# APPNP propagation on one core: GpSimd waits for each group of gathered rows, and the groups are spread wider in the plan

## The chip, the cores and the metric

One core of a Trainium2 chip. The metric is the device time of one execution in microseconds; three runs of the kernel before gave 5177.24 us as their median (5175.8 to 5197.89).

## The reference

Four graph layers run one after the other on 6250 nodes of 128 features and 100000 edges, sorted by destination. Each adds its result to the nodes after a layer norm and a relu: a mean over neighbours with a spectral part (layer 0), a relational convolution (layer 1), an attention layer with a feed-forward part (layer 2), and ten steps of personalised propagation (layer 3). The change touches layer 3 alone. Cut to what matters:

```python
def step(xk, _):
    msg = norm[:, None] * xk[src]
    agg = jax.ops.segment_sum(msg, dst, num_segments=n_nodes)
    return ((1.0 - ALPHA) * agg + ALPHA * h, None)
xK, _ = jax.lax.scan(step, x, None, length=10)
out = jax.nn.relu(xK)
```

`src` and `dst` hold the edges and a loop from each node to itself; `norm` is made of the degrees. Every step reads what the step before it wrote, at every node.

## The kernel before, in words

The nodes lie in 49 tiles of 128 (`NT`). In layer 3 the sum over the edges is made in two ways. For the first 40 destination tiles (`DENSE`) it is a product with a dense adjacency matrix in 8-bit floats, built in layer 0 and kept in device memory. For the last 9 (`POOLED`) it is made from the edges themselves: 145 tiles of 128 edges each, in 37 groups of four (`EG`, `EGROUPS`; the last group has one tile).

**Dense part.** The 40 tiles are 10 chunks of four. For a chunk TensorE multiplies each of the 49 source tiles, as two 16-bit halves, with a 128x512 piece of the adjacency (L1950): 98 products a chunk, 980 a step. SyncE loads the adjacency in three pieces per chunk (L734) into a ring of four, a new one whenever TensorE has used one up. ScalarE copies a chunk's sums (L1438), TensorE turns them with four transposes (L1962), VectorE adds the node's own share (L2847), ScalarE and VectorE make the two halves of the new value (L1429, L2825), and SyncE stores the chunk to `table` or `x_spill`, by turns from step to step (L762).

**Edge part.** GpSimd gathers, for each edge tile, the 128 source rows from the table that the step before has stored, with an indirect DMA (L1003): 128 rows of 512 bytes into `y_rows`, a ring of five groups (`ERING`), each with a semaphore of its own (`y_in`). It may write a group's place again when TensorE has used it (`edge_used`). Before the first group of a step it waits until all nodes of the step before are stored (`y_out0`, `y_out1`). VectorE makes one-hot rows of the destinations (L2835, "hots"), and TensorE multiplies them with the gathered rows (L1980, "edges"), one product per edge tile and destination tile it can touch. When a destination tile has all its edges, VectorE finishes it ("pooled", L2860 and L2863) and SyncE stores it.

**Order.** TensorE, VectorE, ScalarE and SyncE all walk one list, `plan`, each taking its own kinds of entry. An entry has a due time in units, one unit being one dense product; a step is `LONG` = 980 units. Each engine runs its entries strictly in that order, so that an entry that waits holds up all behind it. The due times are fixed by four constants (L48): a chunk's turn comes 10 units after its last product, its store 26 units after, and the first group of edges 64 units into the step with the others `EDGE_GAP` = 20 units apart:

```python
for g in range(EGROUPS):
    plan.append((base + EDGE_LAG + EDGE_GAP * g, 2, "edges", step, g, 0))
    plan.append((base + EDGE_LAG + EDGE_GAP * g - 5 * EDGE_GAP // 2, 5, "hots", step, g, 0))
for i in range(DENSE, NT):
    plan.append((base + EDGE_LAG + EDGE_GAP * pooled_group(i), 3, "pooled", step, i, 0))
    plan.append((base + EDGE_LAG + EDGE_GAP * pooled_group(i) + STORE_LAG - TURN_LAG, 4, "store", step, i, i + 1))
```

The last group (g = 36) is thus due at unit 64 + 20 x 36 = 784. GpSimd does not walk the plan: it runs through the groups as fast as its waits let it. TensorE waits for a group with the count that the change now lets GpSimd wait for as well:

```python
pe.wait_ge(y_in[r], step * row_loads[r] + y_in_before[r]
           + 16 * sum(group_size(q) for q in range(r, g + 1, ERING)))
```

Of the kernel before, what the change touches and what calls it, by code (L numbers as in the profile page):

```python
# [43 lines left out]
EG, ERING, EHOT = 4, 5, 4  # L44
AS_KEPT_FIRST = 4
ADJ_PITCH = 1 << 13
CHUNKS = (DENSE + CHUNK - 1) // CHUNK
TURN_LAG, STORE_LAG, EDGE_LAG, EDGE_GAP = 10, 26, 64, 20  # L48
SCALE = 1024.0

BD, BK = 5, 26
# [37 lines left out]
def build(nc, t, out):  # L89
    ctx = ExitStack()  # L90
    with ctx:
# [23 lines left out]
        def sem(name):  # L115
            name = one_branch.get(name, name)
            if name not in names:
                names[name] = ctx.enter_context(nc.semaphore(name))
            return names[name]
# [30 lines left out]
        def nodes(v):  # L150
            return v[:, 0:NP].rearrange("p (t f) -> p t f", f=D)
# [249 lines left out]
        def group_size(g):  # L401
            return min(EG, EDGE_TILES - g * EG)

        row_loads = [16 * sum(group_size(g) for g in range(r, EGROUPS, ERING)) for r in range(ERING)]
# [78 lines left out]
        y_in = [node_part[k] for k in range(4)] + [sem("first_in0")]  # L483
        y_in_before = [16 * sum(min(CB, TILES - q * CB) for q in range(r, BATCHES, RGROUPS)) for r in range(4)] \
            + [16 * len(range(0, ABATCHES, 3))]

        def settle(eng):

            eng.sem_inc(sem("settled"), 1)
# [359 lines left out]
        def _(pool):  # L849
# [67 lines left out]
            def node_rows(rows_ap, to_v, done=None):  # L917
                for n in range(NT):
                    pool.indirect_dma_start(
                        out=to_v[:, n, :], out_offset=None, in_=rows_ap,  # L920
                        in_offset=bass.IndirectOffsetOnAxis(ap=row_i[:, n:n + 1], axis=0)
                    ).then_inc(done or node_part[n // T7], 16)

            def wait_runs(passes):
                for k in range(2):
                    pool.wait_ge(stored[k], passes * (16 * (NG // 2)) + 16)
                    settle(pool)

            def after_l0(b):
                if b == 0:  # L930
                    relations()
                    attention()
                    after_l2(0)
                    return
                wait_runs(1)
                pool.wait_ge(sem("row_starts"), 1)
                node_rows(runs, nodes(C))
                for k in range(2):
                    pool.wait_ge(sem(f"rel_stored{k}"), 16 * ((NT + 1 - k) // 2))
                sweep(b, rel_table, rel_i)  # L940
                wait_runs(b + 1)
                node_rows(runs, nodes(C))
                after_l1(2)
# [29 lines left out]
            def after_l1(b):  # L973
                pool.wait_ge(sem("row_starts"), 1)
                pool.wait_ge(sem("seeds_zero"), 32)
                pool.wait_ge(sem("scores_ready"), 2)
                for n in range(NT):
                    pool.indirect_dma_start(
                        out=seeds, out_offset=bass.IndirectOffsetOnAxis(ap=seed_i[:, n:n + 1], axis=0),
                        in_=scores[:, n, :], in_offset=None, bounds_check=EP - 1, oob_is_err=False  # L980
                    ).then_inc(sem("seeded"), 16)
                pool.wait_ge(sem("gat_stored"), 16 * (PTN + 1))
                pool.wait_ge(summed, b * NG * GT + CREDIT_SUM)
                sweep(b, gat_table, src_i, keep=True)
                for u in range(SLOTS):
                    pool.wait_ge(gathered[u], (b + 1) * (NG // SLOTS) * 16 * GT)
                wait_runs(b + 1)
                node_rows(runs2, Dw[:, :].rearrange("p (t f) -> p t f", f=WL2))
                after_l2(b)

            def after_l2(b):
                if b == 0:
                    pool.sem_inc(sem("edge_used"), ERING - AS_KEPT_FIRST)
                    def two_steps(pairs):
                        for half in range(2):
                            pool.wait_ge(sem(f"y_out{half}"), pairs * (16 * STORES) + (16 * STORES if half else 16 * PTN))
                            settle(pool)
                            for g in range(EGROUPS):
                                pool.wait_ge(sem("edge_used"), pairs * (2 * EGROUPS) + (half * EGROUPS + g + 1))
                                settle(pool)  # L1000
                                for k in range(group_size(g)):
                                    tile = edge_first + g * EG + k
                                    pool.indirect_dma_start(  # L1003
                                        out=y_rows[:, g % ERING, k, :], out_offset=None, in_=(table, x_spill)[half],
                                        in_offset=bass.IndirectOffsetOnAxis(ap=src_i[:, tile:tile + 1], axis=0)
                                    ).then_inc(y_in[g % ERING], 16)

                    for pairs in range(STEPS // 2 - 1):
                        two_steps(pairs)
                    two_steps(STEPS // 2 - 1)  # L1010
                if b:
                    with pool.Fori(0, STEPS) as s:
                        pool.wait_ge(sem("y_stored"), s * 16 + 16)
                        settle(pool)
                        sweep(s + 3, table, src_i)
                        wait_runs(s + 4)
                        node_rows(runs, nodes(Db), sem("nodes3"))
# [16 lines left out]
            for x in range(EDGE_TILES):  # L1034
                g = x // EG0
# [2020 lines left out]
```

## Time and profile before

| what | value |
|---|---|
| median of three runs | 5177.24 us |
| the profiled execution | 5189.88 us |
| its span, first to last instruction | 5188.1 us |
| mean granted share of TensorE's clock | 0.916 |
| layer 3, first gather of its first step to the end | 2764.1 to 5188.1 us |

The span is one execution seen by the profiler; the execution's own time is 1.8 us longer. Times in the trace count from the span's start. PE is TensorE's matmul, PEld its weight load, DVE VectorE, ACT ScalarE, POOL GpSimd and SP SyncE; a name with q is the engine's sequencer. A line such as L1003 is a line of the kernel. "Idle before" is the time an engine stood still before the instructions of a group, and the name behind the arrow is what ended it; "issue" is time in which it waited for nothing that the profile shows. A DMA named in a chain runs from the start of the instruction that issued it to its landing.

### The profile page before, as it was taken

How to read it: one execution, taken by the hardware profiler on the slowest of the kernel's cores; microseconds unless marked ns; L12 is line 12 of the kernel's file. 1: busy time of each engine (PE TensorE's matmuls, PEld its weight loads, DVE VectorE, ACT ScalarE, POOL GpSimd, SP SyncE). 2: the span in 40 equal slices, each digit the busy share in tenths (PEclk: the TensorE clock that was granted, in tenths of full speed). 3: DMA queues.
4: the chain of work that ended last, by engine and by line, in shares of the span. 5: the costliest groups of instructions: out<-in, count | busy, mean ns of one | idle time of the engine just before them, and what ended most of it. 6: DMA issues, size and time to landing. Idle time of an engine off the chain costs nothing.

```text
span 5188.1 us, 68624 instructions
## 1 busy us (share of the span) xinstructions
PE 4359.7 (84%) x24174; PEld 2785.9 (54%) x24174; DVE 2617.1 (50%) x8500; ACT 1031.0 (20%) x2920; POOL 3164.6 (61%) x3205
## 2 busy tenths in 40 slices
PE   3788588999984665666667999999999999999999
PEld 2666466666664555555544544444454545454444
DVE  7889645565554677777884222323232323222232
ACT  5777511111111011112241000000000000000001
POOL 2665177777776777777725564747474747465564
PEclk9999789999996666688688999999999999999999
DMA  5222222222223334433315665656565656565564
GB/s 143 95 97 96 84 69 70 66 71 70 71 70 74 96 96 95 97 94 91 89 35 188 189 189 177 194 181 192 177 196 177 197 178 190 180 193 185 183 190 143
DMA packets 454494, 682.92 MB, mean 132 GB/s; under 512 B 89794, under 2 KB 235880, under 8 KB 454129
## 3 DMA queue, kind: packets, MB, share of 16 engines
q1 hardware_dynamic: 346116, 463.55, 28.6%
q0 software_dynamic: 101664, 211.69, 16.2%
q8 instruction: 198, 3.24, 0.3%
q10 hardware_dynamic: 6364, 3.20, 0.2%
q14 instruction: 152, 1.24, 0.1%
HBM read 595.40 MB, written 83.11 MB: 131 GB/s over the span
## 4 chain that ended last, share of the span: by engine, by line
PE 32%; POOL 12%; DVE 6%; issue 5%; DMA 4%; ACT 1%; POOLq 0%; DVEq 0%
PE ps L1950 25%; POOL arena L1003 10%; PE pt L1980 3%; POOL E L968 2%; DMA arena<-x_spill,src_i 2%; DMA arena<-table,src_i 1%; DVE B L2479 1%; PE ps L1774 1%; PE ps L1962 1%; DVE arena L2521 1%; PE pt L1782 1%; PE pt L1791 1%; PE ps L1901 0%; DVE arena L2502 0%; DVE bn_st L2149 0%
## 5 line engine op out<-in xcount | busy, mean ns | idle before, releaser
L1950 PE MATMUL ps<-arena,E 128*128 128x512 fp8e4 x4900 | 1097.4, 379 | 29.6 <-DVEq L2807 29.6
L1950 PE MATMUL ps<-arena,A 128*128 128x512 fp8e4 x4900 | 1095.7, 379 | 0.0
L1003 POOL DMA_INDIRECT arena<-table,src_i x725 | 695.0, 959 | 585.3 <-DMA table<-E 365.9
L1003 POOL DMA_INDIRECT arena<-x_spill,src_i x725 | 694.4, 958 | 517.0 <-DMA x_spill<-A 297.5
L953 POOL DMA_INDIRECT arena<-table,src_i x782 | 741.3, 948 | 357.5 <-issue 235.4
L968 POOL DMA_INDIRECT E<-gat_table,src_i x782 | 763.3, 976 | 270.8 <-issue 234.7
L1697 PE MATMUL ps<-E,arena 128*128 128x352 f32 (+22 forms) x2932 | 733.7, 401 | 121.8 <-DMA arena<-table,src_i 113.5
L1950 PEld LDWEIGHTS ps<-arena,E 128*128 128x128 f16 x4900 | 479.9, 98 | 560.2 <-issue 32.2
L1950 PEld LDWEIGHTS ps<-arena,A 128*128 128x128 f16 x4900 | 479.3, 98 | 529.2
L1697 PEld LDWEIGHTS ps<-E,arena 128*128 128x128 f32 x2932 | 488.5, 200 | 294.2 <-DMA arena<-table,src_i 137.5
L2847 DVE SCALAR_TENSOR_TENSOR C<-ps,sc_b,scores 128x128 f32<-128x128 f32 x400 | 112.7, 345 | 819.9 <-PE ps L1962 818.8
L2399 DVE SCALAR_TENSOR_TENSOR E<-arena,pt 128x512 f32<-128x512 bf16 (+5 forms) x782 | 478.4, 675 | 23.9 <-PE ps L1697 23.2
L1774 PE MATMUL ps<-arena,B 128*128 128x144 f32 x2244 | 478.1, 364 | 0.0
L1774 PEld LDWEIGHTS ps<-arena,B 128*128 128x128 f32 x2244 | 391.8, 240 | 8.1 <-issue 6.0
L1038 POOL DMA_INDIRECT A<-first_rows,src_i x145 | 248.6, 1714 | 184.0 <-PE pt L2018 88.8
L2860 DVE SCALAR_TENSOR_TENSOR scores<-pt,sc_b,scores 128x128 f32<-128x128 f32 x90 | 31.6, 351 | 600.4 <-PE pt L1980 600.1
L1507 ACT ACTIVATE E<-ps 128x490 fp8e4<-128x490 f32 (+1 forms) x520 | 307.2, 596 | 104.0 <-PE ps L2034 100.3
L1822 PE MATMUL pt<-ident,E 128*128 128x128 f32 x56 | 25.1, 448 | 350.0 <-ACT E L1237 350.0
L2043 PE MATMUL pt<-arena,E 128*128 128x258 f16 x1960 | 305.2, 276 | 1.4 <-ACT E L1507 1.3
L1438 ACT ACTIVATE O<-ps 128x512 f32<-128x512 f32 x100 | 59.7, 597 | 1122.2 <-PE ps L1950 1121.8
L2975 DVE TENSOR_SCALAR O<-arena 128x245 bf16<-128x245 bf16 x1040 | 242.2, 314 | 49.2 <-PE ps L2034 48.9
L2479 DVE TENSOR_SCALAR B<-w_gat,dst_f 128x256 f32<-128x256 bf16 x784 | 245.0, 381 | 0.0
(351 smaller groups left out, 4764.8 us busy)
## 6 DMA issues: line engine op xcount, KB each, us to landing
arena<-adj SPq DMA_DIRECT2D x200, 1024.0 KB, 5.4
arena<-adj SPq DMA_DIRECT2D x100, 1088.0 KB, 5.7
adj<-E SPq DMA_DIRECT2D x40, 784.0 KB, 3.4
O<-dst_rows SPq DMA_DIRECT2D x112, 224.0 KB, 3.4
arena<-table,src_i POOLq DMA_INDIRECT x1507
x_spill<-A SPq DMA_DIRECT2D x50, 256.0 KB
E<-gat_table,src_i POOLq DMA_INDIRECT x782, 2.6
E<-in_etype SPq DMA_DIRECT2D x781, 16.0 KB
```

What stands on the lines that cost most here:

```text
L953: pool.indirect_dma_start(out=rows_ring[:, k % RING, :], out_offset=None, in_=table, in_offset=bass.IndirectOffsetOnAxis(ap=src_i[:, k:k + ...
L968: pool.indirect_dma_start(out=att_rows[:, b % 3 * AB + at, :], out_offset=None, in_=gat_table, in_offset=bass.IndirectOffsetOnAxis(ap=src_ ...
L1003: pool.indirect_dma_start(out=y_rows[:, g % ERING, k, :], out_offset=None, in_=(table, x_spill)[half], in_offset=bass.IndirectOffsetOnAxis ...
L1038: pool.indirect_dma_start(out=rows0[:, x % (2 * EG0), :], out_offset=None, in_=first_rows, in_offset=bass.IndirectOffsetOnAxis(ap=src_i[:, ...
L1507: act.activation(made[:, i % MADE, :, 2 * BD * q:2 * BD * q + w], ps[pair % 4][:, 0:w * NT].rearrange("p (d j) -> p j d", j=NT), ACT.Copy, ...
L1697: mm = pe.matmul(ps[m % 4][:, (lo - WD * m) * BASES:(hi - WD * m) * BASES], rows_ring[:, k % RING, :], m_ring[:, k % MS, lo - first_dst(k) ...
L1774: mm = pe.matmul(ps[i % 2][:, 0:WL2], edge_hot[:, (2 * b + half) % 3, k % AH, i % 2 * P:(i % 2 + 1) * P], weighted_rows[:, b % 2, k, :], s ...
L1950: mm = pe.matmul(chunk_banks[n % 2][:, 0:len(some) * P], y[:, i, h * D:(h + 1) * D], adj_ring[:, piece % ADJ_RING, 0:len(some), at:at + P] ...
L2043: mm = pe.matmul(bank0_of(m)[:, 0:2 * LO], made[:, m % MADE, j, :], y16[:, j, :], start=(j == 0), stop=(j == NT - 1))
L2399: dve.scalar_tensor_tensor(m_ring[:, k % MS, w, :], bc(iota_h[:, w], BASES), dst_rel[:, k:k + 1], row_bc(made_c[:, c % 2, at, :], w.stop - ...
L2479: a = dve.tensor_scalar(edge_hot[:, g % 3, k, :], iota_y, dst_f[:, g * AH + k:g * AH + k + 1], None, ALU.is_equal)
L2975: dve.tensor_scalar(hot_code[:, g % HOT, 0:BW], iota_w[:, 0:BW], slot_c[:, g // P, g % P:g % P + 1], None, ALU.is_equal).then_inc(sem("hot ...
```

## The change

The groups of edges are planned 25 units apart instead of 20, so that the last is due at unit 964 instead of 784, with its one-hots, its pooled tiles and their stores moved accordingly. And GpSimd, behind the gathers of each group, waits until the group's rows have landed, by the count that TensorE waits for, before it goes on to the next group.

```diff
-TURN_LAG, STORE_LAG, EDGE_LAG, EDGE_GAP = 10, 26, 64, 20
+TURN_LAG, STORE_LAG, EDGE_LAG, EDGE_GAP = 10, 26, 64, 25
...
                                         in_offset=bass.IndirectOffsetOnAxis(ap=src_i[:, tile:tile + 1], axis=0)
                                     ).then_inc(y_in[g % ERING], 16)
+                                pool.wait_ge(y_in[g % ERING], y_in_before[g % ERING] + (2 * pairs + half) * row_loads[g % ERING]
+                                             + 16 * sum(group_size(q) for q in range(g % ERING, g + 1, ERING)))
```

## Rows read from the trace of the kernel before

**Rows 1.** The page: busy tenths of TensorE and GpSimd in 40 slices.

```profile
PE   3788588999984665666667999999999999999999
...
POOL 2665177777776777777725564747474747465564
```

**Rows 2.** Busy time by engine in one stretch, all ten steps of layer 3.

```profile
core 0: us, PE busy (x) PEld busy (x) DVE busy (x) ACT busy (x) POOL busy (x), PEclk, DMA share, GB/s
2764.00:5184.00 2420.00, 2375.20 (x12083) 1183.35 (x12080) 704.34 (x2995) 198.72 (x590) 1389.43 (x1450) 1.00 0.60 184
```

**Rows 3.** The chain of waits at a step's end: start us, us, what.

```profile
3677.63 0.44 PE pt L1980 x4
...
3685.08 21.15 PE ps L1950 x98
...
3727.82 0.45 PE ps L1962 x4
...
3730.33 2.28 DMA table<-E
...
3733.48 0.94 POOL arena L1003
```

**Rows 4.** Groups by line in layer 3, then line L1980's instructions and waits.

```profile
L1003 POOL DMA_INDIRECT arena<-table,src_i x725 | 695.0, 959 | 585.3 <-DMA table<-E 365.9 <-issue 210.0 <-PE pt L1980 9.4
...
L1980 PE MATMUL pt<-arena,rows x1170: 272/273/284, 2776.6 to 5135.7; 128*128 128x256 f16 x195
...
L1980 PE MATMUL pt<-arena,rel_i x360: 272/273/284, 2786.1 to 5126.5; 128*128 128x256 f16 x180
...
L1980 PE MATMUL pt<-arena,weight_e x360: 272/273/283, 2791.3 to 5131.3; 128*128 128x256 f16 x180
...
  DMA arena<-x_spill,src_i: 64.2, 76
  DMA arena<-table,src_i: 53.3, 64
```

**Rows 5.** Instructions in order of time: start us, us, engine, line, [idle before].

```profile
3491.44 0.94 POOL L1003 DMA_INDIRECT arena<-x_spill,src_i  x1 [58.96 <-DMA x_spill<-A]
3492.69 0.94 POOL L1003 DMA_INDIRECT arena<-x_spill,src_i  x1 [0.30 <-issue]
...
3495.19 0.94 POOL L1003 DMA_INDIRECT arena<-x_spill,src_i  x1 [0.30 <-issue]
...
3497.77 0.61 PE L1980 MATMUL pt<-arena,rows 128*128 128x256 f16 x4
...
3549.82 0.36 SPq L734 DMA_DIRECT2D arena<-adj  x1
...
3551.00 0.94 POOL L1003 DMA_INDIRECT arena<-x_spill,src_i  x1 [0.30 <-issue]
...
3556.10 0.61 PE L1980 MATMUL pt<-arena,weight_e 128*128 128x256 f16 x4 [0.69 <-DMA arena<-x_spill,src_i]
```

**Rows 6.** Who waited for whom in one step: us, times, longest.

```profile
POOL arena L1003 <- DMA x_spill<-A: 59.0, 1, 59.0
```

**Rows 7.** The chain through layer 3: middle, shortest and longest of 29 gathers.

```profile
3899.52 5.33 DMA arena<-table,src_i
...
4035.06 4.81 DMA arena<-x_spill,src_i
...
4368.16 6.92 DMA arena<-table,src_i
```

**Rows 8.** The adjacency loads' queue, same step: packets, MB, share of engines.

```profile
q1 hardware_dynamic: 22416, 35.33, 45.9%
```

**Rows 9.** Layer 1: TensorE's idle time before a product, and the stretch after it.

```profile
1115.46 3.58 PE L1697 MATMUL ps<-E,arena 128*128 128x224 f32 x8 [2.07 <-DMA arena<-table,src_i]
...
1115.70:1119.10 3.40, 3.40 (x10) 2.55 (x10) 0.00 (x0) 0.00 (x0) 2.49 (x4) 0.50 0.20 53
```

## The prediction, made before the change was run

> **What bounds the kernel now.** I read the page first: of 5188 us, the last 47% belongs to layer 3, where TensorE is busy nine tenths or more of every slice, while GpSimd is at five to seven tenths [rows 1]. The stretch table narrows it: over the 2420 us of layer 3 TensorE is busy 2375 us, at a granted clock of 1.00 [rows 2]. So layer 3 is TensorE's, and I next asked what one of its ten steps is made of. The chain of waits gives the unit: 98 dense products take 21.15 us, so one takes 0.2158 us, a turn of four transposes 0.45 us, four edge products 0.44 us [rows 3]. A step has 980 dense products, 10 turns and 189 edge products (1890 in all [rows 4]): 211.5 + 4.5 + 20.8 = 236.8 us of TensorE. The first gather of one step starts at 3491.44 us and of the next at 3733.48 [rows 3, 5]: a step lasts 242.0 us. Some 5.2 us a step are therefore lost to waits, and TensorE names gathered rows as their cause [rows 4].
>
> GpSimd is the second line to see. It issues 145 gathers a step, each 0.959 us with a gap of 0.30 us behind it [rows 4, 5]: 1.26 us apart, 5.0 us for a group of four, 182 us for a step. Then it sits idle 59.0 us until the stored nodes of the step have landed [rows 6]. It has slack over the step but hardly any inside it: 20 units of the plan are 20 x 0.2158 + 0.56 of edge products + 0.12 of turns = 5.0 us of TensorE, the same as GpSimd's pace. That is why a group whose landing meets other transfers stalls TensorE.
>
> What GpSimd does not do today is wait for a landing: the next gather starts 1.25 us after the last [rows 5], while the rows of the one before are still on their way. The change makes it wait.
>
> **The wait.** It stands behind the fourth gather of each group. Behind it on GpSimd's queue is the next group's first gather, and after the 37th group the wait for the stored nodes; TensorE's edge products wait for the gathers, and TensorE runs in order, so the dense products behind them wait too. A group's period on GpSimd becomes three issue pitches, plus the time from the start of the fourth gather to its landing, plus the time from the landing to the next start. The last is not in the trace for this wait; the nearest row is GpSimd's other wait for a transfer: the store ends at 3730.33 + 2.28 = 3732.61 and the gather starts at 3733.48, 0.87 us later [rows 3]. I take 0.87; the lower end is the 0.30 us between gathers that follow each other [rows 5].
>
> The landing is the term that matters. Lower end: the first group of a step, with no other gather queued before it, has its fourth gather at 3495.19 and TensorE released at 3497.77: 2.58 us [rows 5]. Upper end: the 29 groups of layer 3 that the chain of waits passes through took from 4.81 to 6.92 us, median 5.33 [rows 7]. These are late ones by choice, and what made them late stands beside one of them: a load of the adjacency issued at 3549.82, a gather at 3551.00, landed by 3556.10 [rows 5]. The loads' queue fills 45.9% of the transfer engines over a step [rows 8]. The same loads over a longer step fill less, 45.9% x 242 / 311 = 36%, and I take that as the share of groups that meet one: 0.36 x 5.33 + 0.64 x 2.58 = 3.57 us.
>
> The Trainium skill, "DMA: Bandwidth & Descriptors", section "Anatomy of one DMA — SWDGE (gpsimd) path", puts a transfer of this kind at about 2.0 us plus its bytes at 436 GB/s. For 65.5 KB that is an estimate of 2.15 us, with which the sum below would end at 5341 us; the 2.58 and 5.33 us of the rows are longer, and the rows decide.
>
> Period: 3 x 1.26 + 3.57 + 0.87 = **8.22 us**, against 5.0 now. No gather of the next group overlaps it.
>
> **The step.** GpSimd cannot start the next step before the last chunk of nodes is stored, so a step is 36 periods plus a tail: the last group's landing (one tile, taken as 3.57 us), its two edge products (0.22), the 26 units that the plan has between them and the last chunk's turn (964 to 990; 5.61), and from the turn's start to the next first gather 3733.48 - 3727.82 = 5.66 us [rows 3]. The tail is 15.06 us and the step 36 x 8.22 + 15.06 = **311.0 us**, 69.0 more than 242.0. TensorE's 236.8 us fit under it: between groups it has 25 units, 5.40 + 0.56 + 0.12 = 6.07 us, and waits 2.15 us.
>
> **The wider plan.** The gap of 25 moves the last group from unit 784 to 964 and costs no instruction. At the old gap the tail would have 206 units instead of 26, 38.9 us more in each step; so this half gives back more than a third of what the wait would cost, but not the wait. The one-hots that VectorE makes 62 units ahead instead of 50 need the group four before, planned 100 units earlier: covered, VectorE being busy 704 of 2420 us [rows 2]. The last single tile is stored at unit 980, still before the last chunk's 1006, so SyncE's queue, where adjacency loads stand behind stores, waits for nothing new. These I cost at nothing; if SyncE did block, the four pieces of its ring (some 130 units, 28 us) are the cover. The ring of gathered rows never fills, since GpSimd is behind.
>
> **Sum.** 10 x 69.0 = 690 us. The profiled execution took 5189.9 us (span 5188.1), 12.6 over the median of 5177.2; against its own time the result is 5880, against the median **5867 us**. About 0.5%, 26 us, is what a measurement of this kernel can tell.
>
> **Rivals.**
> *Short landings.* Loads and gathers no longer meet, as both follow TensorE: 0.87 + 3.75 + 2.58 = 7.20 us a group, tail 14.07, step 273.3, +313: 5490 us. With a wake-up of 0.30 it is 5285. Against it: a step still has 30 loads for 37 groups. Chance 0.13. On the other side, two groups in three meeting a load give a landing of 4.41, a period of 9.06 and 6178 us; all of them 6518.
>
> *The clock falls.* In layer 1 TensorE stood idle for 2.07 us before 1115.46, and from 1115.70 to 1119.10 the granted clock was 0.50, 1.2 GHz instead of 2.4 [rows 9]; in layer 3, with shorter waits, it never fell. Waits of 2.15 us before every group could bring this back. One such stretch takes 1.7 us of work from TensorE: 6.07 + 1.7 = 7.77 us, still under 8.22, so hidden. The point from which it decides is 2.15 us lost in a group. A stretch of twice the length in every group would give 9.47 us, a tail with its 26 units at half speed of 20.7, and +1196: 6373 us. Against it: a TensorE that has become the slower one has no idle time left. The Trainium skill, "TensorE: Matmul & The Clock Gate", section "Loop structure matters more than you think", warns of this pattern, a wait for a transfer before each burst of products running it cold; layer 1's row agrees. Chance 0.11.
>
> *Faster.* If the wait were met when it is reached, or a group's period stayed within TensorE's 6.07 us, the wider plan alone would count: the 5.2 us lost in a step go but for the first group's, about 1 us, and the time is 5177 - 42 = 5135. The point is a period of 6.30 us (242.0 = 36 x 6.30 + 15.06), which leaves 6.30 - 3.78 - 0.87 = 1.65 us for a landing whose shortest row is 2.58. TensorE's wait uses the same count and does stall on it, so the count is not met early. Chance 0.03.
>
> **Numbers.** The forecast has 0.72, the rivals 0.13, 0.11 and 0.03, and 0.01 is left for the rest. The range runs from the short landings, 5490, to two groups in three meeting a load, 6180. Of the signs, faster gets 0.02 and the same 0.01 from the last rival; all else is slower.
>
> **What would show it.** The profile after should have GpSimd idle about 3.5 us (3.57 + 0.87 - 0.96) before each group but the first of a step, 360 times, released by the gathered rows, and 0.30 us inside a group; TensorE waiting some 2 us before most groups, over 700 us in layer 3; steps near 311 us; and GpSimd's wait for stored nodes down from 59 us to about 11. A step below 280 says that landings are short, TensorE's clock under 0.9 in layer 3 that the clock did it, and a step under 242 that the wait does not bind.

## The result, and the profile after

Median of nine runs 5787.31 us (5775.71 to 5820.39), against 5188.09 us for ten runs of the kernel before: a ratio of 1.1168, 95% interval 1.1144 to 1.1193. The change makes the kernel slower by some 600 us; 5867 had been forecast, in a range from 5490 to 6180.

The page and the table of stretches after the change (layer 3 now runs from 2756 us on; they answer to [rows 1, 2]; the columns are those of rows 2):

```profile
PE   3888589998845566665888788888888888888888
...
POOL 2661577777767777771454444444445444444444
```

```profile
2756.00:5775.00 3019.00, 2565.53 (x12081) 1215.62 (x12079) 712.51 (x2995) 196.47 (x590) 1384.92 (x1450) 0.94 0.48 148
```

The clock granted to TensorE in layer 3 is 0.94 now, and it is busy 2566 of 3019 us: 453 us idle, where it was 45 before. GpSimd is as busy as before, 1385 us, spread over 600 us more. The chain of waits through layer 3 names the line that ended last:

```profile
by line: POOL arena L1003 30.3%; DMA arena<-x_spill,src_i 18.5%; DMA arena<-table,src_i 17.0%; issue 15.5%; PE ps L1952 13.6%; PE pt L1982 4.4%; PE ps L1964 0.3%; POOLq L489 0.2%; DVE C L2849 0.0%; DVE X L2823 0.0%; ACT O L1440 0.0%; DVEq L
```

The same view of the kernel before:

```profile
by line: PE ps L1950 54.4%; POOL arena L1003 22.0%; issue 8.1%; PE pt L1980 5.6%; DMA arena<-x_spill,src_i 3.6%; DMA arena<-table,src_i 2.9%; PE ps L1962 1.3%; DMA x_spill<-A 0.5%; DVE C L2847 0.5%; DMA table<-E 0.4%; DVE A L2825 0.2%; DVE 
```

TensorE's dense products held 54% of layer 3; now they hold 14% (a part of that in name only: where a wait of GpSimd is put under PE's name, as told below, the chain goes on along TensorE), and gathers being issued, gathers under way and the gaps and restarts between them hold four fifths. One group and the beginning of the next in that chain (start us, us, what):

```profile
3276.18 1.00 POOL arena L1003
...
3277.49 0.94 POOL arena L1003
...
3278.74 0.94 POOL arena L1003
...
3279.98 4.72 DMA arena<-x_spill,src_i
...
3284.73 0.04 POOLq L489
3284.78 0.73 issue
3285.51 0.94 POOL arena L1003
```

Four gathers, 1.24 to 1.31 us apart, much as before [rows 5]; the fourth starts at 3279.98 and lands 4.72 us later, delayed as in [rows 7]; then 0.80 us until the next gather starts at 3285.51, of which 0.73 lie between the end of a step on GpSimd's queue that raises a semaphore (POOLq L489) and the first gather. The kernel has this step, together with the wait for a free place in the ring, ahead of every group. GpSimd issues nothing from 3280.92 to 3285.51. Over layer 3, the instructions of the gathers' line and what they waited for (us, times):

```profile
  PE pt L1982: 500.4, 157
...
  DMA arena<-x_spill,src_i: 301.8, 98
  DMA arena<-table,src_i: 288.9, 95
```

The 350 waits under the names of PE and of the gathered rows are all the new wait: 1091.1 us, 3.12 each. That part is put under PE's name because TensorE's release of the group's place comes some 0.7 us behind the landing, so it is the later of the two that GpSimd's next instruction asks for; that release is not what it waited for, as the ring has five places. From the fourth gather's start to its landing it is then 3.12 + 0.955 - 0.80 = 3.27 us on average. The other ten waits stand under "issue" (see the last section).

The end of a step, on GpSimd, and the chain across it:

```profile
3338.19 0.94 POOL L1003 DMA_INDIRECT arena<-x_spill,src_i  x1 [0.30 <-issue]
3341.60 0.94 POOL L1003 DMA_INDIRECT arena<-x_spill,src_i  x1 [2.46 <-PE pt L1982]
3358.43 0.94 POOL L1003 DMA_INDIRECT arena<-table,src_i  x1 [15.89 <-DMA table<-E]
```

```profile
3338.19 2.61 DMA arena<-x_spill,src_i
...
3340.84 0.61 PE pt L1982 x4
3341.46 5.61 PE ps L1952 x26
3347.07 0.11 PE pt L1982
3347.18 5.61 PE ps L1952 x26
3352.79 0.44 PE ps L1964 x4
```

GpSimd's idle time for stored nodes is down from 59.0 us [rows 6] to 15.89; the prediction had said about 11 behind the last landing, and of the 15.89 some 2.5 us are that landing. TensorE does not wait for the last group: 26 products behind the group before it are on the chain, then its own product at 3347.07, then 26 more up to the turn. From the last gather's start to the next step's first it is 16.83 us.

### The profile page after: what moved, and what is told of

Its sections match the earlier page's. It is cut to its first block, busy times and chain, and to the rows that moved or that the text cites. A ratio compares the mean times of both kernels' runs of the same rounds, so it can differ in the third digit from the quotient of the medians.

```text
span 5780.4 us, 68624 instructions
## 1 busy us (share of the span) xinstructions
PE 4554.4 (79%) x24174; PEld 2822.2 (49%) x24174; DVE 2626.4 (45%) x8500; ACT 1029.2 (18%) x2920; POOL 3149.5 (54%) x3205
## 3 DMA queue, kind: packets, MB, share of 16 engines
q14 instruction: 151, 1.24, 0.1%
## 4 chain that ended last, share of the span: by engine, by line
DMA 19%; POOL 17%; PE 13%; issue 9%; DVE 5%; ACT 1%; POOLq 0%; DVEq 0%
POOL arena L1003 16%; DMA arena<-x_spill,src_i 10%; DMA arena<-table,src_i 9%; PE ps L1952 7%; PE pt L1982 2%; POOL E L968 2%; DVE B L2481 1%; PE ps L1776 1%; PE pt L1784 1%; DVE arena L2523 1%; PE pt L1793 0%; PE ps L1903 0%; DVE bn_st L2151 0%; DVE arena L2504 0%; ACT A L1305 0%
## 5 line engine op out<-in xcount | busy, mean ns | idle before, releaser
L1952 PE MATMUL ps<-arena,E 128*128 128x512 fp8e4 x4900 | 1160.7, 395 | 29.6 <-DVEq L2809 29.6
L1952 PE MATMUL ps<-arena,A 128*128 128x512 fp8e4 x4900 | 1161.1, 395 | 0.0
L1952 PEld LDWEIGHTS ps<-arena,E 128*128 128x128 f16 x4900 | 497.8, 102 | 607.8 <-issue 113.2
L1952 PEld LDWEIGHTS ps<-arena,A 128*128 128x128 f16 x4900 | 497.5, 102 | 577.2 <-issue 81.8
L2837 DVE TENSOR_SCALAR weight_e<-w_gat,dst_f 128x256 f16<-128x256 bf16 x360 | 80.5, 299 | 598.0 <-PE pt L1982 598.0
L1982 PE MATMUL pt<-arena,rows 128*128 128x256 f16 x1170 | 181.1, 298 | 180.9 <-DMA arena<-x_spill,src_i 94.9
```

The source lines that it names most:

```text
L1952: mm = pe.matmul(chunk_banks[n % 2][:, 0:len(some) * P], y[:, i, h * D:(h + 1) * D], adj_ring[:, piece % ADJ_RING, 0:len(some), at:at + P] ...
L1982: mm = pe.matmul(edge_banks[i % 2][:, 0:2 * D], step_hot[g % EHOT][:, k, i % 2 * P:(i % 2 + 1) * P], y_rows[:, r, k, :].bitcast(F16), star ...
```

## The experiments

The theory: GpSimd goes round in a chain of three issue pitches, a landing and a restart for each group; a step is 36 such periods and a tail, since the next step's rows are stored last. After the change a period is, from the first gather of a step to its last, 7.93 us on average over ten steps (3048.85 to 3341.60 is one step, 8.13). 36 x 7.93 + 16.83 = 302.3 us a step, against 242.0: ten times 60.3 is the loss. The rivals: the wider plan has a share in it; the wait costs by itself; TensorE's lower clock does it.

**The two halves of the change, alone.**

```diff
 # first run, against the changed kernel: the wait stays
-TURN_LAG, STORE_LAG, EDGE_LAG, EDGE_GAP = 10, 26, 64, 25
+TURN_LAG, STORE_LAG, EDGE_LAG, EDGE_GAP = 10, 26, 64, 20
...
 # second run, against the changed kernel: the plan stays
-pool.wait_ge(y_in[g % ERING], ...)
```

> The wait alone, groups still planned 20 units apart. Theory (a chain of waits: a step is 36 periods of GpSimd of 7.93 us, as measured after the change, plus a tail): behind the last group TensorE now has 206 units instead of 26, 180 x 0.2158 = 38.8 us more in each step: 36 x 7.93 + 16.8 + 38.8 = 341 us a step, some 990 us over before, 6180 us. Rival 1 (the place in the plan does not matter, since TensorE waits for GpSimd anyway): as after the change, 5787 us. Rival 2 (the wider plan is what costs time): less than 5787 us.

Measured: 6204.8 us, ratio 1.1967 (1.1937 to 1.1997). The wait alone is worse than both halves together, as the theory has it. The place in the plan does matter. The end of a step in its chain of waits:

```profile
3383.69 6.13 PE ps L1952 x20
3389.82 0.11 PE pt L1982
...
3392.53 21.15 PE ps L1952 x98
```

Behind the last group's single product at 3389.82 the chain runs through more than two chunks of dense products before it can close the step; the last gather starts at 3383.4 and the next step's first at 3440.9, 57.5 us instead of 16.8; over the nine step ends it is 56.8 us on average. That is 40.0 us more, where 38.8 had been expected.

> The wider plan alone, no wait. Theory: TensorE's waits for gathered rows, some 5 us a step, go but for those of the first groups, about 1 us: 42 us less than before, 5146 us beside a median of 5188. Rival 1: the waits come back elsewhere (the first groups, the end of a step), no change, 5188 us. Rival 2 (the wider plan is itself part of the loss): slower than before.

Measured: 5133.89 us, ratio 0.9912 (0.9892 to 0.9933): 0.9% faster than the kernel before, with 1 outside the interval. What TensorE's edge products waited for in layer 3, and the table of stretches:

```profile
  DMA arena<-x_spill,src_i: 9.0, 13
  DMA arena<-table,src_i: 6.8, 11
```

```profile
2766.00:5125.00 2359.00, 2350.72 (x12012) 1181.06 (x12010) 704.40 (x2988) 196.46 (x590) 1371.86 (x1438) 1.00 0.60 188
```

64.2 and 53.3 us [rows 4] have become 9.0 and 6.8 (both counts take weight loads and products together), and TensorE is idle for 8 us in layer 3. The wider plan was no part of the loss; it is a gain of its own, hidden under the wait, and this kernel beats both.

**Is it the wait, or what it waits for?**

```diff
-pool.wait_ge(y_in[g % ERING], ...)
+if g:   # the group before
+    pool.wait_ge(y_in[(g - 1) % ERING], ...)
```

> As after the change, but GpSimd waits for the landing of the group before the one it has just issued. Theory (the loss is the landing, 3.3 us, in which nothing is issued): the landing now lies beside four issues of 1.26 us, so the wait is met when it is reached but for landings over 5 us; a period of 5.0 to 5.9 us is under TensorE's 6.07, and the time is that of the wider plan alone, within 20 us: 5140 to 5165 us. Rival (a wait on GpSimd's queue for rows costs by itself, since its queue stops running ahead): 0.8 us or more for each of 360 waits that shows on TensorE, 290 us over before or more.

Measured: 5132.18 us, ratio 0.9906 (0.988 to 0.9932), the same as the wider plan alone. With one group in flight behind the one being waited for, the wait is nearly always met. GpSimd's idle time within the steps of layer 3, in this run and then in that of the wider plan alone:

```profile
  issue: 564.4, 1352
...
  DMA arena<-table,src_i: 12.2, 40
  DMA arena<-x_spill,src_i: 11.3, 34
  PE pt L1984: 9.0, 14
```

```profile
  issue: 395.1, 1245
...
  PE pt L1980: 204.4, 195
```

Together they are 596.9 us in 1440 gathers with the wait and 599.5 without. Beyond the gap of 0.30 between any two gathers [rows 5] most of that is time in which the ring of five groups is full; without the wait it stands under the name of TensorE, which frees the places, with it mostly under "issue" (there too the gather starts some 0.76 us after TensorE has freed a place). So a wait on this queue costs nothing by itself here; what costs is that nothing else is under way.

**Half as many waits, and twice as many.**

```diff
+if g % 2:   # first run: behind every second group
     pool.wait_ge(y_in[g % ERING], ...)
...
+if k == 1:  # second run: behind a group's second gather too
+    pool.wait_ge(y_in[g % ERING], ... + 16 * 2)
```

> As after the change, but GpSimd waits behind every second group only. Theory: two groups take 7 x 1.265 + 3.27 + 0.80 = 12.9 us, 6.46 a group, just over TensorE's 6.07: 18 x 12.9 + 16.8 = 249 us a step, 5188 + 70 = 5260 us. Rival (each wait costs the same share of the loss): half the waits, half the loss, 5188 + 300 = 5490 us.

> As after the change, with a second wait in each group, behind its second gather. Theory (each wait costs a landing and a restart in which nothing is issued): a group takes 2 x (1.26 + 3.3 + 0.80) = 10.7 us, a step 36 x 10.7 + 16.8 = 402 us, 5188 + 1600 = 6790 us. Rival (the loss goes with the number of waits, 600 us for one in each group): 5188 + 1200 = 6390 us.

Measured: 5295.3 us, ratio 1.0224 (1.0198 to 1.0249), and 6591.44 us, 1.2741 (1.2699 to 1.2783). With 18, 36 and 72 waits a step the loss is 114, 600 and 1417 us. It is no straight line, because TensorE's own 6.07 us a group cover the first part of GpSimd's period: half the waits bring it to some 6.5 us, and most of the loss goes. Twice the waits came 200 us under the expectation, and the term that was off is the restart. One group in the chain of that run, with its two waits:

```profile
3316.10 2.46 DMA arena<-x_spill,src_i
3318.56 0.26 issue
3318.82 0.94 POOL arena L1003
...
3320.07 5.03 DMA arena<-x_spill,src_i
...
3325.12 0.04 POOLq L489
3325.16 0.73 issue
3325.89 0.94 POOL arena L1003
```

Behind the wait in the middle of a group the next gather starts 0.26 us after the landing; behind the wait at its end, where the semaphore step (L489) stands in between, 0.79 us after it. Over layer 3 the first kind takes 0.26 us on average and the second 0.80, but for nine. 0.54 us less in 360 waits are 194 us. The landings, counted in the trace, were no shorter for the second wait: 3.13 us on average behind the second gather and 3.34 behind the fourth, against 3.27 after the change.

**What makes a landing long.**

```diff
 def load_adj(n):
+    if n < ADJ_RING:
+        first, last = PARTS3[0]
+    else:
+        some, last = some[0:1], first + 1
```

> As after the change, but every load of the adjacency behind the first four is cut to one tile of 128 columns (the sums are then made from stale pieces; products, waits and gathers stay as they are). Theory (what lengthens a landing is the loads): every landing takes some 2.55 us instead of 3.27 on average, so a period is 3.75 + 2.55 + 0.80 = 7.10 us and a step 36 x 7.10 + 15.5 = 271 us: 5188 + 290 = 5480 us. Rival 1 (landings vary for another reason, such as the rows that they read): as after the change, 5787 us. Rival 2 (gathers that nobody disturbs still land in 3.3 us because they disturb each other): as rival 1.

Measured: 5529.85 us, ratio 1.0678 (1.0646 to 1.0711). A group's last gather and the next group's first in its chain, then GpSimd's waits by name:

```profile
3316.92 2.65 DMA arena<-table,src_i
...
3319.61 0.62 PE pt L1986 x4
3320.24 0.13 issue
3320.37 0.94 POOL arena L1007
...
3324.11 2.51 DMA arena<-table,src_i
```

```profile
POOL arena L1007 <- PE pt L1986: 487.4, 200, 3.3
...
POOL arena L1007 <- DMA arena<-table,src_i: 180.6, 76, 3.1
...
POOL arena L1007 <- DMA arena<-x_spill,src_i: 168.7, 71, 2.9
```

836.7 us in 347 waits, 2.41 each: a landing of 2.57 us, and the 2.58 of [rows 5] is thus the undisturbed one. The restart is 0.80 us here as well, under either name (3316.92 + 2.65 = 3319.57 to 3320.37). A step takes 277 us, 6 more than expected: the tail stays at 16.8, because TensorE's 52 units set it, the pitch is a little above 1.25, and the restart is 0.86 on average (nine are longer; see the last section). So the loads hold some 25 of the 60 us that a step has lost (302.3 - 277), and the undisturbed landing and the restart the rest.

**TensorE and its clock.** Half of the dense products left out, once with the change and once with the wider plan alone.

```diff
-for h in range(2):
+for h in range(1):
     mm = pe.matmul(chunk_banks[n % 2][:, 0:len(some) * P], y[:, i, h * D:(h + 1) * D], ...)
```

> As after the change, with half of the dense products left out (the lower halves of the source tiles), so that TensorE has some 106 us less to do in each step. Theory (GpSimd's chain of issue, landing and restart sets the step, TensorE and its clock don't): only the 26 units behind the last group become shorter, 2.8 us a step: 5787 - 28 = 5760 us, within 100 us as loads fall at other moments. Rival (TensorE, slowed by a lower clock in its waits, sets part of the step): each microsecond of products that goes shortens the step, some 1050 us less, near 4730 us; with half of it, 5260 us.

> The same half of the dense products left out, groups 25 units apart, no wait on GpSimd: the pair of the run before it, with the step set by GpSimd's issue. Theory: 36 x 5.05 + 14 = 196 us a step, 5188 - 460 = 4720 us; the wait's price without TensorE's cover is then 36 x (7.93 - 5.05) = 104 us a step, 1040 us. Rival (the transfers cannot land gathers at that pace when loads come faster): 210 us a step or more, 4860 us or more, and a price under 900 us.

Measured: 5877.84 us, ratio 1.135 (1.1313 to 1.1387), and 4759.05 us, 0.9197 (0.9169 to 0.9224). Against their own runs of before, the changed kernel with half of the products is some 100 us slower than with all of them (703 us over, instead of 599); without the wait the same cut makes it some 370 us faster, and its steps take 200 us, between the 196 and the 210 of the two expectations. The stretch table of layer 3, with the wait and then without:

```profile
2770.00:5868.00 3098.00, 1874.51 (x7154) 835.82 (x7151) 716.65 (x2995) 194.58 (x590) 1381.34 (x1446) 0.80 0.46 143
```

```profile
2770.00:4740.00 1970.00, 1467.62 (x7120) 719.84 (x7120) 703.27 (x2971) 191.96 (x583) 1370.93 (x1434) 0.92 0.71 224
```

With the wait TensorE is idle for 1223 of 3098 us. Half of its dense work is gone and its clock is down to 0.80, and the step is no shorter. If TensorE, slowed or not, had set the step, it would have come down by the 106 us of products. The wait's price without TensorE's cover is 5877.84 - 4759.05 = 1119 us (1040 expected), 112 a step. The 100 us more were not foreseen. GpSimd's waits by name,

```profile
  DMA arena<-table,src_i: 474.6, 128
  DMA arena<-x_spill,src_i: 456.6, 127
...
  PE pt L1982: 272.8, 95
```

are 1203.9 us in 350, 3.44 each: a landing of 3.60 us instead of 3.27, which over 360 groups is 119 us. Counted in the trace, a load of the adjacency is issued between 3.5 us before the fourth gather's start and 1 us after it in 61% of the groups here and in 47% after the change. It may be that a TensorE that is done sooner frees its pieces in a bunch right behind each landing, so that the loads meet the next group. That was not tried.

## Why the prediction was right

The mechanism and the point where it binds held; the terms of the period, as the prediction put them and as measured:

| term | predicted | measured |
|---|---|---|
| three pitches | 3.78 us | 3.80 us |
| landing of the fourth gather | 3.57 us | 3.27 us |
| restart | 0.87 us | 0.80 us; 0.86 us with nine long ones |
| period | 8.22 us | 7.93 us |
| tail, without the 36 periods | 15.06 us | 16.83 us |
| step | 311.0 us | 302.3 us |

**The landing** is the term that was mis-sized, and it makes the 80 us between 5867 and 5787: 0.30 x 36 x 10 = 108 us too much, with 18 us too little in the tail and a few in the pitch. The loads' share of the transfer engines came out as forecast, 36%:

```profile
q1 hardware_dynamic: 220848, 347.57, 36.5%
```

But the prediction used this share of the engines' time as the share of groups that meet a load, and the two are not the same. Counted in the trace as above, 47% of the groups have a load issued beside their fourth gather. These landed in 4.03 us on average, the other 53% in 2.60: 0.47 x 4.03 + 0.53 x 2.60 = 3.27. So the share was too low, 36% for 47%, and the price too high, 5.33 us for 4.03, and the two errors partly cancel; that the result lies within 80 us of the forecast is in part luck. With the right share and the price as it was taken, the landing would have been 3.9 us and the time some 110 us above the forecast. The price came from 29 gathers that the chain of waits had picked because they were late: an upper end, as the prediction had also called it, and no mean. Both could have been counted beforehand: in the trace of the kernel before, a load is issued beside 53% of the fourth gathers, and these land in 4.34 us on average, the others in 2.68.

**The restart** is 0.80, and the row of the store's wait, 0.87, was the right neighbour: the semaphore step stands behind that wait too, twice. It is not the price of a wait as such. In the kernel with two waits a group, where a gather follows its wait directly, it is 0.26 us, near the lower end of 0.30 that the prediction had named.

**The tail**: the last group's landing was put in the sum, but TensorE, with 26 units of its own between the last two groups, arrives later than the rows: 5.6 us of products stand where 3.8 had been put.

**The wider plan** was priced well: alone it gave 5134 us where 5135 was worked out for the rival in which only it counts, with a gain of 48 us over its own runs of before where 42 had been forecast, and 40.0 us of tail where 38.9 had been.

**The clock** did fall, as that rival said, without its price: 0.94 in layer 3, with 243 waits of TensorE's products for gathered rows of 1.85 us on average. What the lower clock takes comes out of TensorE's idle time: it is busy 190 us longer with the same products, and idle for 453 us and not the 700 that the prediction had listed as a sign. GpSimd does not wait for TensorE within a step, and where TensorE closes the step, its 26 products took 5.61 us as at the full clock; the tail is 16.82 to 16.84 us at all nine step ends. The Trainium skill, "TensorE: Matmul & The Clock Gate", section "Loop structure matters more than you think", is right that such a loop runs colder; here the trace agrees with it on the clock, and no run shows a price of its own in time: with half of the products, at 0.80, the step was set elsewhere.

**A gather's time.** The rule of the Trainium skill, "DMA: Bandwidth & Descriptors", section "Anatomy of one DMA — SWDGE (gpsimd) path", an estimate of 2.15 us, is below the 2.57 us of the undisturbed run, and would have put the result at 5341 instead of 5787. The section "Queues, rings and completion order" of the same page of the Trainium skill, by which an engine goes from queue to queue packet by packet, is in line with the 0.70 us that went with the loads; the order of the packets themselves no run here shows.

## What to carry to other kernels

Before a wait is put behind a batch of transfers, add up the whole round, issue, landing and restart, and compare it with what the consumer needs for the batch: a landing that was free beside the next issue becomes part of every period. With the wait one batch behind, this kernel lost nothing (5132 us against 5134 without a wait). What stands on the queue between the wait and the next issue is part of the round as well: here 0.54 of the 0.80 us of a restart go with a semaphore step and a wait that is already met. A kernel that only moves that step was not run. And when a loss has come with two edits, run each alone: here one of them, the wider plan, is a gain of 0.9% that the other had buried.

## What the runs showed of the hardware

In the changed kernel and in all others with the wait behind each group, nine of GpSimd's 360 restarts took 3.17 us instead of 0.80, at the same groups in each. One of them, its first gather:

```profile
3183.48 0.94 POOL L1003 DMA_INDIRECT arena<-x_spill,src_i  x1 [4.68 <-issue]
```

The idle time of 4.68 us is put under "issue": the rows had landed 3.17 us before the gather, and no later event is in the profile. Five more pauses of 1.9 us lie inside a group, before its second gather. Together they come about every 25 groups, after 121 to 127 of GpSimd's instructions. That speaks for the supply of instructions to its queue, but it was not tried. The wait is not needed for it: the wider plan alone has the five pauses inside a group, 1.95 us each. Before the change no gather's idle time under "issue" was over 0.32 us; now these pauses cost some 3 us a step.
